# Attention: who writes the 16-bit high parts of q and k

## The chip, the cores and the metric

One core of one Trainium2 chip runs the whole program. The metric is the device time of one execution in microseconds (us), the median of several.

## The reference, cut to what matters

The input `x` has 4 sequences ("images" below, index `b`) of 512 tokens with 288 channels. A first stage rotates it by a matrix that depends on a condition; then come three layers, each with an attention half and an MLP half (the second layer's MLP routes over four experts). The attention half of every layer is:

```python
qkv = h @ W_qkv + b_qkv                     # h: normalized, shifted and scaled x
q, k, v = split into 16 heads of 18 channels
scores = einsum('bhqd,bhkd->bhqk', q * 18 ** -0.5, k)
attn = softmax(scores, axis=-1)
o = einsum('bhqk,bhkd->bhqd', attn, v)
x = x + gate * (o @ W_proj + b_proj)
```

Everything is fp32. Only images 1, 2 and 3 of each layer's attention are touched by the change; the stage before, image 0 and the MLP halves are not.

## The kernel before, in words

**Numbers in two parts.** A product of fp32 numbers is made of 16-bit ones: each operand is split into a high part (its fp16 cast) and a low part (the fp32 value minus the high part, as fp16), and three products are added. For q and k the parts lie in `qk_parts` (`PT` in the code): index 0 of its second dimension is the high part, index 1 the low part. Five tiles `c` = 0 to 4 (`NQK` = 5) hold all q and k heads of an image, 126 or 108 partitions by 512 tokens each.

**How an attention half runs.** Images go one after the other, and each is worked in 16 units `U` = 0 to 15 (four groups of heads by four blocks of keys). In one unit TensorE computes four score tiles (`scores`, line 1208, two at a time), two score tiles for the row maxima of heads that come later (`scores_for_max`, L1191), and the weighted sum of values of the unit before (`weighted`, L1220). ScalarE turns each score tile into exponentials (`exps`, L1075), VectorE takes the maxima (`take_max`, L1306). The next image is prepared beside this: in units 2 to 6 TensorE computes one q/k tile per unit (`qk_tile`, the helper `dense`, L81), seven matmuls. So image b+1's q and k are made while image b is scored; there are 3 x 3 = 9 such stretches of 5 units in the program. Image 0 has its tiles made before its first unit, or in the MLP half before.

**The score ring.** Score tiles and q/k tiles share a ring of three PSUM banks (`NST = 3`, `st0` to `st2`). TensorE may write a bank again only when ScalarE has counted it as read (`s_str`). Per unit the ring takes: two score tiles, the q/k tile (units 2 to 6), two score tiles. `scores` asks for both of its banks before its first matmul.

**What happens to a q/k tile.** ScalarE (`qk`, L1065) reads the PSUM bank twice, with the same bias and scale: once into the high part as fp16, once as fp32 into one of three slots of `v32` (`h_or_qk`). The second read frees the bank. GpSimd (`low`, helper `low_part`, L779) then subtracts: low = fp32 copy minus high part. It frees the slot for ScalarE and lets SyncE send the parts on:

```python
sp.wait_ge(s_lo[b], NK + 2)
stack(sp, b, 1, K_SLOTS[0:4])
sp.wait_ge(s_lo[b], NK + 3)
stack(sp, b, 1, K_SLOTS[4:6])
sp.wait_ge(s_lo[b], NLOW)
stack(sp, b, 0, Q_SLOTS[0:4])
```

(`NK` = 3, `NLOW` = 8; `s_lo[b]` counts the low parts done for image b.) These are 45 DMAs per image (L788) from `qk_parts` into `k_stack` and `q_stack`, of which the score matmuls read. The first stack group of the next image is needed in unit 10, where the maxima of its first head pair begin.

**Order of the work.** Each engine has its own instruction list, written out by hand in the loops over `b` and `U`; nothing reorders it. On GpSimd the order matters in units 2 to 8: the DMAs that put a row of maxima beside q (`max_row`, L968) come ahead of the low part in units 2 and 6; after the last low part (unit 6) comes `tokens_split` (L882 to L886) for the image before, from unit 7 on, whose result TensorE transposes in unit 8 (`by_channel`, L1169). Before ScalarE writes tile 0 of an image into `qk_parts`, it waits until the DMAs that read the image before out of it have landed (nine semaphores in the first layer's image 1, four otherwise).

Of the kernel before, what the change touches and what calls it, by code (L numbers as in the profile page):

```python
# [31 lines left out]
NK, KC = 3, 96  # L32
# [638 lines left out]
HD_ROWS = [len(c) * D for c in CHUNKS]  # L671
# [12 lines left out]
K_DMAS, Q_DMAS = [6, 6, 6, 9], [6, 0, 6, 6]  # L684
NSTK = len(K_DMAS)
NLOW = NK + NQK
# [82 lines left out]
def low_part(eng, T, h, b, r):  # L769

    PT, slot = T["qk_parts"], (NLOW * b + r) % 3
    if r < NK:
        src, hi, lo = T["v32"][0:KCH[r], slot, :], part_of(h, r, 0, slice(0, NTOK)), lo_of(h, r)
        if r == 2:
            src, hi = src[LOW_H], hi[LOW_H]
    else:
        c = r - NK
        src, hi, lo = T["v32"][0:HD_ROWS[c], slot, :], PT[0:HD_ROWS[c], 0, c, :], PT[0:HD_ROWS[c], 1, c, :]
    return eng.tensor_tensor(lo, src, hi, ALU.subtract)  # L779
# [34 lines left out]
def attention_half(nc, io, T, l):  # L814
# [6 lines left out]
    with nc.cleanup_on_exit(), ExitStack() as ctx:  # L821
# [6 lines left out]
        def sem(name):  # L828
# [4 lines left out]
        qkb, bv, bp, gbc, xn, hT, v32, PT, QS, KS = (T["qk_bias"], T["v_bias"], T["proj_bias"], T["gates_att"], T["xn"],  # L833
                                                    T["h_att"], T["v32"], T["qk_parts"], T["q_stack"], T["k_stack"])
# [26 lines left out]
        s_stk, s_q0 = T["s_stk"][l], T["s_q0"][l]  # L861
# [10 lines left out]
        def gathered(key):  # L872

            return MM[key] + 1

        def h_of(b):
            return hT if b < B else T["h_mlp"]
# [12 lines left out]
        def stacked(i, b):  # L890

            return 16 * (K_DMAS[i] * (b + 1) + Q_DMAS[i] * b)
# [4 lines left out]
        @block.sync  # L897
        def _(sp):
            load_w1(sp, io, T["staging"], T["mlp_of"][l][0], T["s_raw"])
            if not prepared:  # L900
                sp.dma_start(qkb[:], io[f"qk_b{l}"]).then_inc(s_qkb_in, 16)
                for par in range(2):
                    for i in range(2):
                        sp.dma_start(KS[64 * par + KS_ROWS:64 * par + KS_ROWS + 1, i, :, :], T["row_one"][:]).then_inc(s_set, 16)
                load_attention_rows(sp, io, T, l, s_small)
                sp.wait_ge(s_lo[0], NK + 2)
                stack(sp, 0, 1, K_SLOTS[0:7])
                sp.wait_ge(s_lo[0], NK + 3)
                stack(sp, 0, 1, K_SLOTS[7:9])
            mlp_loads = load_mlp_rows(sp, io, T, l, s_mlp)  # L910
            for b in range(1, B):
                if b >= 2:
                    sp.wait_ge(s_st, ST["st", b - 2, 15, 3] + 1)
# [6 lines that stand above are left out]
                stack(sp, b, 1, K_SLOTS[6:9])  # L920
                stack(sp, b, 0, Q_SLOTS[4:6])

            sp.wait_ge(s_w, 2)
            load_w2(sp, io, T["staging"], T["mlp_of"][l][0], T["s_raw"])
            sp.wait_ge(s_mlp, mlp_loads)
# [5 lines left out]
        def _(pool):  # L931
            done = Order(pool, s_pool)
# [19 lines left out]
            def low(b, r):  # L952
                if r < NK:
                    pool.wait_ge(s_str, ST["h", b, r] + 1)
                else:
                    pool.wait_ge(s_str, ST["qk", b, r - NK] + 1)
                if r == 2:
                    pool.wait_ge(s_lo[b], 2)
                low_part(pool, T, h_of(b), b, r).then_inc(s_lo[b], 1)
                if r == 2:  # L960
                    pool.wait_ge(s_lo[b], 3)
# [71 lines left out]
        @block.scalar  # L1033
        def _(act):

            def taken(b, r):

                if r >= 3:
                    act.wait_ge(s_lo[b], r - 2)
                elif b > 0:  # L1040
                    act.wait_ge(s_lo[b - 1], NLOW - 2 + r)

            def h_chunk(b, c):
                n = ST["h", b, c]
                if 0 < b < B and c == 0:
                    act.wait_ge(s_mmr, gathered(("v", b - 1, NT - 1)))
                taken(b, c)
                act.wait_ge(s_st, n + 1)
                v, of = (0, b) if b < B else (2, 0)
                for to in (part_of(h_of(b), c, 0, slice(0, NTOK)), v32[0:KCH[c], (NLOW * b + c) % 3, :]):  # L1050
                    a = act.activation(to, st_slots[n % NST][0:KCH[c], :], ACT.Identity, bias=mods[0:KCH[c], l, v, c, of:of + 1],
                                       scale=mods[0:KCH[c], l, v + 1, c, of:of + 1])
                a.then_inc(s_str, 1)

            def qk(b, c):
                M, n = HD_ROWS[c], ST["qk", b, c]
                if b > 0 and c == 0:
                    for i in range(NSTK):
                        act.wait_ge(s_stk[i], stacked(i, b - 1))
                        if b == 1 and Q_DMAS[i]:  # L1060
                            act.wait_ge(s_q0[i], 16 * Q_DMAS[i])
                taken(b, NK + c)
                act.wait_ge(s_st, n + 1)
                for to in (PT[0:M, 0, c, :], v32[0:M, (NLOW * b + NK + c) % 3, :]):
                    a = act.activation(to, st_slots[n % NST][0:M, :], ACT.Identity, bias=qkb[0:M, c:c + 1], scale=QK_SCALE / WS)  # L1065
                a.then_inc(s_str, 1)

            def exps(b, U, hds):
                G = 16 * b + U
                if hds[0] == 0 and G >= 2:  # L1070
                    act.wait_ge(s_av, G - 1)
                for hd in hds:
                    n = ST["st", b, U, hd]
                    act.wait_ge(s_st, n + 1)
                    act.activation(E[:, U % 2, hd, :], st_slots[n % NST][:], ACT.Exp,  # L1075
                                   scale=float(D) ** -0.5 / ROW_ONE).then_inc(s_str, 1)

            def o_group(b, g):
                act.wait_ge(s_av, 16 * b + 4 * g + 4)
                if b >= 2:  # L1080
                    act.wait_ge(s_mmr, gathered(("tok", b - 2, NT - 1)))
                act.activation(oT[:, b % 2, g, :], av[:], ACT.Copy).then_inc(s_oT, 1)  # L1082

            def o_channels(b, t):
                if t >= 2:
                    act.wait_ge(s_mm, MM["proj", b, t - 2] + 1)
                elif b > 0:
                    act.wait_ge(s_mm, MM["proj", b - 1, t + 2] + 1)
                n = ST["chan", b, t]
                act.wait_ge(s_st, n + 1)  # L1090
                act.activation(oP[:, t % 2, :], st_slots[n % NST][:].bitcast(F16)[:, 0:XB], ACT.Copy).then_inc(s_str, 1)

            if not prepared:
                for c in range(NK):
                    h_chunk(0, c)
                act.wait_ge(s_qkb, 1)
                for n in range(NQK):
                    qk(0, n)
            for i in range(2):
                act.activation(V[:, i, :, :, :].rearrange("p t h e -> p (t h) e"),  # L1100
                               ident[:, 0:1].unsqueeze(2).to_broadcast([128, NT * H, 32]), ACT.Identity, bias=1.0,
                               scale=0.0).then_inc(s_ones, 1)
            h_chunk(1, 0)
            for b in range(B):
                for U in range(16):
                    exps(b, U, (0, 1))
                    if U % 4 == 1 and (U > 1 or b > 0):
                        if U > 1:
                            o_group(b, U // 4 - 1)
                        else:  # L1110
                            o_group(b - 1, 3)
                    if U < 2:
                        h_chunk(b + 1, U + 1)
                    if b + 1 < B and 2 <= U < 2 + NQK:
                        qk(b + 1, U - 2)
                    exps(b, U, (2, 3))
                    if b > 0 and U in (8, 10, 12, 14):
                        o_channels(b - 1, (U - 8) // 2)
                    if b + 2 <= B and U == 15:
                        h_chunk(b + 2, 0)  # L1120
            o_group(B - 1, 3)
            for t in range(NT):
                o_channels(B - 1, t)
# [884 lines left out]
```

## Time and profile before

| | us |
|---|---|
| three runs | 1941.75, 1946.73, 1947.29 |
| median | 1946.73 |
| profiled execution, its time | 1948.81 |
| profiled execution, span of its trace | 1947.1 |
| TensorE busy | 1673.3 |
| VectorE busy | 1185.4 |
| ScalarE busy | 1037.5 |
| GpSimd busy | 462.1 |

The time of a run is a little more than the span from the first to the last instruction (1.7 us here). Busy times say how much each engine has to do in all, not which of them waits for which in a given stretch; for that the timeline of a unit has to be read. Engines are called PE (TensorE), PEld (its weight load), DVE (VectorE), ACT (ScalarE), POOL (GpSimd) and SP (SyncE) in the rows. Instructions on ACT overlap by about 0.1 us: their starts lie closer together than the duration of one.

### The profile page before, as it was taken

Reading aid. Unit: us, or ns where it says so; the run is one execution under the profiler, and the core shown is the slowest. Engines: PE = TensorE matmul, PEld = TensorE weight load, DVE = VectorE, ACT = ScalarE, POOL = GpSimd, SP = SyncE. Lnnn points to the kernel's source line nnn. Section 1 sums busy time; section 2 is a strip of 40 time slices with the busy share of each in tenths; the row PEclk is TensorE's granted clock in tenths of the full one; section 3 lists DMA queues with packets and bytes.
Section 4 is the critical chain, followed back from the end, with each engine's and each line's share of the span. In section 5 each row is a group of like instructions: output and inputs, shape, how many; then the busy total and the mean of one; then the engine's idle time right before and its main releaser. Section 6 shows DMA issues by size and latency. Waiting matters only on the chain. (4 is left out here: it accounts for less than half of the span.)

```text
span 1947.1 us, 28399 instructions
## 1 busy us (share of the span) xinstructions
PE 1673.3 (86%) x10090; PEld 807.3 (41%) x10090; DVE 1185.4 (61%) x2547; ACT 1037.5 (53%) x1950; POOL 462.1 (24%) x755
## 2 busy tenths in 40 slices
PE   7899976788876996888876999999999688887798
PEld 2335624223322663323323666666666222232465
DVE  4566634777773674677764774455544676675465
ACT  1311103576773663676774654555556477766454
POOL 1111133325433014325433000000003234353100
PEclk9999998799997998899998999999999799999799
DMA  5130002111101103011102101010101111010000
GB/s 149 34 76 1 1 1 79 44 27 31 38 1 31 50 1 86 21 26 29 38 1 57 60 1 61 1 61 3 33 1 34 52 38 33 18 26 29 1 16 35
DMA packets 43389, 64.49 MB, mean 33 GB/s; under 512 B 12920, under 2 KB 30976, under 8 KB 43250
## 3 DMA queue, kind: packets, MB, share of 16 engines
q1 hardware_dynamic: 38450, 59.82, 11.3%
q0 software_dynamic: 4800, 2.87, 0.6%
q8 instruction: 82, 1.34, 0.3%
q14 instruction: 57, 0.47, 0.1%
HBM read 38.76 MB, written 2.39 MB: 21 GB/s over the span
## 5 line engine op out<-in xcount | busy, mean ns | idle before, releaser
L1306 DVE TENSOR_REDUCE a_minus_max<-a_mx 128x2 f32<-128x1024 f32 x384 | 466.9, 1224 | 186.3 <-PE a_mx L1191 181.7
L1075 ACT ACTIVATE a_exp_scores<-a_st 128x512 f32<-128x512 f32 x768 | 417.2, 598 | 159.1 <-PE a_st L1208 147.3
L1878 DVE TENSOR_TENSOR m_hidden_parts<-m_hidden,m_hidden_parts 128x512 f16<-128x512 f32 x216 | 148.8, 690 | 304.3 <-ACT m_hidden L1691 304.1
L1691 ACT ACTIVATE m_hidden_parts<-m_hidden,mlp_b 128x512 f16<-128x512 f32 x216 | 148.3, 686 | 195.7 <-PE m_hidden L81 195.5
L81 PE MATMUL m_hidden<-h_mlp_parts,w_parts 128*128 128x512 f16 x864 | 216.0, 387 | 19.9 <-PEq L821 19.9
L1752 PE MATMUL m_out<-m_w_even,m_hidden_parts 128*128 128x288 f16 x1728 | 231.6, 286 | 0.0
L1208 PE MATMUL a_st<-q_stack,k_stack 55*128 55x512 f16 x768 | 153.6, 392 | 76.7 <-ACT a_exp_scores L1075 73.5
L1220 PE MATMUL a_av<-a_exp_scores,a_v_with_ones 128*32 128x512 f32 x1536 | 212.5, 628 | 2.5 <-ACT a_o_T L1082 2.5
L1191 PE MATMUL a_mx<-k_stack,q_stack 54*128 54x512 f16 x768 | 156.0, 401 | 53.6 <-DVE a_minus_max L1306 33.1
L1752 PEld LDWEIGHTS m_out<-m_w_even,m_hidden_parts 128*128 128x128 f16 x1728 | 168.7, 98 | 64.2
L1208 PEld LDWEIGHTS a_st<-q_stack,k_stack 55*128 55x128 f16 x768 | 41.9, 93 | 298.5 <-ACT a_exp_scores L1075 194.7
L1691 ACT ACTIVATE m_hidden<-m_hidden,mlp_b 128x512 f32<-128x512 f32 x216 | 147.0, 681 | 0.0
L1615 POOL TENSOR_TENSOR m_ln_rstd<-m_ln_var_eps,minus_half 128x4 f32<-128x4 f32 x11 | 12.3, 1120 | 539.7 <-DVE m_ln_var_eps L1800 539.7
L81 PEld LDWEIGHTS m_hidden<-h_mlp_parts,w_parts 128*128 128x128 f16 x864 | 85.3, 99 | 104.9 <-issue 28.3
L1752 PE MATMUL m_out<-m_w_odd,m_hidden_parts 128*128 128x288 f16 x864 | 115.2, 286 | 0.0
L354 ACT ACTIVATE squares_unused<-qr_rows 64x289 f32<-64x289 f32 (+31 forms) x64 | 26.7, 417 | 155.6 <-DVE qr_rows L554 155.6
L81 PE MATMUL m_hidden<-h_mlp_parts,m_w_odd 128*128 128x512 f16 x432 | 105.0, 379 | 0.0
L968 POOL DMA_DIRECT2D q_stack<-a_minus_max_T x96 | 50.6, 530 | 223.5 <-DVE a_minus_max_T L1315 223.2
L1752 PEld LDWEIGHTS m_out<-m_w_odd,m_hidden_parts 128*128 128x128 f16 x864 | 84.3, 98 | 32.4
L375 PE MATMUL bank<-qr_rows,identity 64*64 64x288 f32 (+42 forms) x128 | 69.8, 647 | 21.8 <-DVE qr_rows L554 17.5
L779 POOL TENSOR_TENSOR qk_parts<-h_or_qk,qk_parts 108x512 f16<-108x512 f32 (+1 forms) x55 | 63.7, 1159 | 103.7 <-ACT h_or_qk L1065 63.7
L311 POOL TENSOR_TENSOR norm<-norm,exponent_half 64x1 f32<-64x1 f32 x64 | 34.7, 543 | 205.8 <-ACT squares_unused L354 205.8
(286 smaller groups left out, 2466.3 us busy)
## 6 DMA issues: line engine op xcount, KB each, us to landing
k_stack<-qk_parts SPq DMA_DIRECT2D x252, 36.0 KB
raw_weights<-in_w SPq DMA_DIRECT2D x6, 1152.0 KB, 5.7
q_stack<-qk_parts SPq DMA_DIRECT2D x108, 54.0 KB
ada_weights<-in_ada_w SPq DMA_DIRECT2D x2, 1944.0 KB, 15.4
raw_weights<-in_w SPq DMA_DIRECT2D x3, 1296.0 KB, 6.2
m_w_raw<-in_w SPq DMA_DIRECT2D x3, 1296.0 KB, 6.5
raw_weights<-in_qkv_w SPq DMA_DIRECT2D x3, 864.0 KB, 5.3
raw_weights<-in_w SPq DMA_DIRECT2D x18, 144.0 KB, 6.2
```

The costliest lines, as they stand in the source:

```text
L81: mm = pe.matmul(out, part_of(lhs, c, l, lhs_cols), part_of(rhs, c, r, rhs_cols), start=(n == 0), stop=(n == len(PASSES) - 1))
L375: pe.matmul(bank[k % 2][0:D0, k:C], pick, AT[:, k:C], start=True, stop=True).then_inc(s_bc, 1)
L779: return eng.tensor_tensor(lo, src, hi, ALU.subtract)
L968: pool.dma_start(QS[64 * par + KS_ROWS:64 * par + KS_ROWS + 1, b % 2, 2 * g:2 * g + 2, :], MT[8 * par:8 * par + 8, k % 2, :]).then_inc(s_m ...
L1075: act.activation(E[:, U % 2, hd, :], st_slots[n % NST][:], ACT.Exp, scale=float(D) ** -0.5 / ROW_ONE).then_inc(s_str, 1)
L1191: mm = pe.matmul(to[:, par * 512:(par + 1) * 512], QS[at0:at0 + KS_ROWS, b % 2, p, t * 128:(t + 1) * 128], KS[at0:at0 + KS_ROWS, b % 2, p, ...
L1208: pe.matmul(to[par][:], KS[64 * par:64 * par + KS_ROWS + 1, b % 2, 2 * g + p, j * 128:(j + 1) * 128], QS[64 * par:64 * par + KS_ROWS + 1, ...
L1220: m = pe.matmul(av[32 * hd:32 * hd + 32, :], V[:, b % 2, j, 4 * g + hd, :], E[:, U % 2, hd, :], start=(j == 0), stop=(j == 3))
L1306: dve.tensor_reduce(MX[:, (4 * b + p // 2) % 2, :].rearrange("p (i j) -> p i j", i=2)[:, :, at0:at0 + 1].squeeze(2), mx_slots[MM[key] % 2] ...
L1691: a = act.activation(to, hb[f % 3][:], ACT.Gelu_apprx_tanh, bias=b1[:, n, f:f + 1], scale=1.0 / WS)
L1752: mm = pe.matmul(ob[t][:, 0:C], Hs[:, a, f % 3, t * 128:(t + 1) * 128], W2[n % 2][:, w, f, :], start=(f == 0 and q == 0), stop=(f == NF - ...
L1878: dve.tensor_tensor(Hs[:, 1, f % 3, :], g32[:, F % 2, :], Hs[:, 0, f % 3, :], ALU.subtract).then_inc(s_hs, 1)
```

## The change

ScalarE no longer writes the high part of q and k for images 1 to 3: it reads the bank once, into the fp32 slot. GpSimd casts that slot into `qk_parts` as fp16, waits for the cast, and subtracts as before. The wait for the DMAs of the image before moves from ScalarE to GpSimd, since GpSimd is now the first to write `qk_parts`. Image 0 in the first layer's attention half keeps its two reads, and so does image 0 of later layers, which is made in the MLP half.

```diff
@@ gpsimd, low(b, r)
                 if r < NK:
                     pool.wait_ge(s_str, ST["h", b, r] + 1)
                 else:
+                    if r == NK:
+                        for i in range(NSTK):
+                            pool.wait_ge(s_stk[i], stacked(i, b - 1))
+                            if b == 1 and Q_DMAS[i]:
+                                pool.wait_ge(s_q0[i], 16 * Q_DMAS[i])
                     pool.wait_ge(s_str, ST["qk", b, r - NK] + 1)
+                    M = HD_ROWS[r - NK]
+                    done(pool.tensor_copy(PT[0:M, 0, r - NK, :], v32[0:M, (NLOW * b + r) % 3, :]))
@@ scalar, qk(b, c)
                 M, n = HD_ROWS[c], ST["qk", b, c]
-                if b > 0 and c == 0:
-                    for i in range(NSTK):
-                        act.wait_ge(s_stk[i], stacked(i, b - 1))
-                        if b == 1 and Q_DMAS[i]:
-                            act.wait_ge(s_q0[i], 16 * Q_DMAS[i])
                 taken(b, NK + c)
                 act.wait_ge(s_st, n + 1)
-                for to in (PT[0:M, 0, c, :], v32[0:M, (NLOW * b + NK + c) % 3, :]):
+                for to in (PT[0:M, 0, c, :],) * (b == 0) + (v32[0:M, (NLOW * b + NK + c) % 3, :],):
                     a = act.activation(to, st_slots[n % NST][0:M, :], ACT.Identity, bias=qkb[0:M, c:c + 1], scale=QK_SCALE / WS)
                 a.then_inc(s_str, 1)
```

ScalarE's list in units 3 to 5 of an image (L1065 writes the two copies, L1075 the exponentials, L1082 a finished group of outputs), before:

```order
L1065 ACTIVATE qk_parts<-a_st,qk_bias 126x512
L1065 ACTIVATE h_or_qk<-a_st,qk_bias 126x512
L1075 ACTIVATE a_exp_scores<-a_st 128x512 x4
L1065 ACTIVATE qk_parts<-a_st,qk_bias 108x512
L1065 ACTIVATE h_or_qk<-a_st,qk_bias 108x512
L1075 ACTIVATE a_exp_scores<-a_st 128x512 x4
L1082 ACTIVATE a_o_T<-a_av 128x512
```

and with the change:

```order
L1067 ACTIVATE h_or_qk<-a_st,qk_bias 126x512
L1077 ACTIVATE a_exp_scores<-a_st 128x512 x4
L1067 ACTIVATE h_or_qk<-a_st,qk_bias 108x512
L1077 ACTIVATE a_exp_scores<-a_st 128x512 x4
L1084 ACTIVATE a_o_T<-a_av 128x512
```

One of five activations per q/k tile is gone, 45 in the program; nothing else moved on this engine.

GpSimd's list from unit 2 to unit 7 of a middle image (the two DMAs are `max_row`, L779 the low parts, the second DMA pair and the last low part are unit 6, L882 begins `tokens_split`), before:

```order
L968 DMA q_stack<-a_minus_max_T 1x8x128 x2
L779 TENSOR_TENSOR qk_parts<-h_or_qk,qk_parts 126x512 x2
L779 TENSOR_TENSOR qk_parts<-h_or_qk,qk_parts 108x512 x2
L968 DMA q_stack<-a_minus_max_T 1x8x128 x2
L779 TENSOR_TENSOR qk_parts<-h_or_qk,qk_parts 108x512
L882 CAST a_o_token_parts<-a_o_normalized 128x288
```

and with the change, from unit 3:

```order
L963 CAST qk_parts<-h_or_qk 126x512
L779 TENSOR_TENSOR qk_parts<-h_or_qk,qk_parts 126x512
L963 CAST qk_parts<-h_or_qk 108x512
L779 TENSOR_TENSOR qk_parts<-h_or_qk,qk_parts 108x512
L963 CAST qk_parts<-h_or_qk 108x512
L779 TENSOR_TENSOR qk_parts<-h_or_qk,qk_parts 108x512
L975 DMA q_stack<-a_minus_max_T 1x8x128 x2
L963 CAST qk_parts<-h_or_qk 108x512
L779 TENSOR_TENSOR qk_parts<-h_or_qk,qk_parts 108x512
L882 CAST a_o_token_parts<-a_o_normalized 128x288
```

A cast stands ahead of each of the five low parts; the DMAs and `tokens_split` keep their places in the list, the latter and the last pair behind more work than before.

## Rows read from the trace of the kernel before

**Rows 1.** The page: busy time of each engine
```profile
PE 1673.3 (86%) x10090; PEld 807.3 (41%) x10090; DVE 1185.4 (61%) x2547; ACT 1037.5 (53%) x1950; POOL 462.1 (24%) x755
```
**Rows 2.** Busy us (x) of PE, PEld, DVE, ACT, POOL; PEclk: units 3 to 6
```profile
425.40:442.50 17.10, 15.41 (x95) 5.21 (x97) 11.15 (x14) 13.87 (x26) 5.64 (x6) 1.00 0.14 34
```
**Rows 3.** Waits, whole program: total us, times, longest
```profile
PE a_st L1208 <- ACT a_exp_scores L1075: 73.5, 142, 1.6
```
**Rows 4.** Timeline of unit 4, image 1, layer 0: start, us, engine, instruction [idle before]
```profile
429.72 0.39 PE L1208 MATMUL a_st<-q_stack,k_stack 55*128 55x512 f16 x2 [0.46 <-ACT a_exp_scores L1075]
430.26 1.50 PE L81 MATMUL a_st<-h_att_parts,w_att_parts 128*108 128x512 f16 x6
...
432.45 1.06 PE L1220 MATMUL a_av<-a_exp_scores,a_v_with_ones 128*32 128x512 f32 x8
433.97 0.39 PE L1208 MATMUL a_st<-q_stack,k_stack 55*128 55x512 f16 x2 [0.46 <-ACT a_exp_scores L1075]
...
432.08 0.69 ACT L1065 ACTIVATE qk_parts<-a_st,qk_bias 108x512 f16<-108x512 f32 x1 [0.80 <-PE a_st L81]
432.66 0.68 ACT L1065 ACTIVATE h_or_qk<-a_st,qk_bias 108x512 f32<-108x512 f32 x1
433.23 2.30 ACT L1075 ACTIVATE a_exp_scores<-a_st 128x512 f32<-128x512 f32 x4
```
**Rows 5.** Timeline, units 8 to 9 of the same image: TensorE where no score waits
```profile
448.73 1.07 PE L1220 MATMUL a_av<-a_exp_scores,a_v_with_ones 128*32 128x512 f32 x8
...
449.73 0.39 PE L1208 MATMUL a_st<-q_stack,k_stack 55*128 55x512 f16 x2
```
**Rows 6.** Timeline: the ends of units 2 and 6, same image
```profile
425.46 0.39 PE L1208 MATMUL a_st<-q_stack,k_stack 55*128 55x512 f16 x2 [0.27 <-ACT a_exp_scores L1075]
...
442.41 0.44 DVE L1287 BATCH_NORM_STATS2 a_ln_stats<-x_tokens 128x6 f32<-128x288 f32 x1
...
442.48 0.39 PE L1208 MATMUL a_st<-q_stack,k_stack 55*128 55x512 f16 x2 [0.25 <-ACT a_exp_scores L1075]
...
443.13 1.23 DVE L1306 TENSOR_REDUCE a_minus_max<-a_mx 128x2 f32<-128x1024 f32 x1 [0.28 <-PE a_mx L1191]
```
**Rows 7.** Groups by line on GpSimd: its casts
```profile
L882 POOL CAST a_o_token_parts<-a_o_normalized 128x288 f16<-128x288 f32 x36 | 15.2, 423 | 67.2 <-DVE a_o_normalized L1335 66.6
...
L92 POOL CAST w_att_parts<-raw_weights 128x1152 f16<-128x1152 f32 x2 | 2.3, 1144 | 0.1
```
**Rows 8.** What touches the tile qk_parts: ns min/median/max; last, its DMAs
```profile
L779 POOL TENSOR_TENSOR qk_parts<-h_or_qk,qk_parts x55: 1152/1157/1176, 368.0 to 1704.5; 108x512 f16<-108x512 f32 x33, 126x512 f16<-126x512 f32 x22
...
DMA to landing us min/median/max: 1.8/2.2/3.5
```
**Rows 9.** Timeline, image 1 of layer 0: GpSimd after unit 6, and its reader
```profile
442.77 1.03 POOL L968 DMA_DIRECT2D q_stack<-a_minus_max_T  x2 [3.94 <-DVE a_minus_max_T L1315]
...
443.81 1.17 POOL L779 TENSOR_TENSOR qk_parts<-h_or_qk,qk_parts 108x512 f16<-108x512 f32 x1
...
445.08 0.42 POOL L882 CAST a_o_token_parts<-a_o_normalized 128x288 f16<-128x288 f32 x1
...
448.35 0.45 PE L1169 MATMUL a_st<-identity,a_o_token_parts 128*128 128x128 f16 x5
```
**Rows 10.** Timeline, image 0 of layer 0: GpSimd, SyncE, and unit 10 on TensorE
```profile
366.94 1.03 POOL L968 DMA_DIRECT2D q_stack<-a_minus_max_T  x2 [4.76 <-DVE a_minus_max_T L1315]
368.03 1.15 POOL L779 TENSOR_TENSOR qk_parts<-h_or_qk,qk_parts 126x512 f16<-126x512 f32 x1
370.12 1.16 POOL L779 TENSOR_TENSOR qk_parts<-h_or_qk,qk_parts 126x512 f16<-126x512 f32 x1 [0.94 <-ACT h_or_qk L1065]
...
371.30 13.34 SPq L788 DMA_DIRECT2D k_stack<-qk_parts  x18
385.96 0.70 SPq L788 DMA_DIRECT2D q_stack<-qk_parts  x1
...
393.05 0.38 PE L1191 MATMUL a_mx<-k_stack,q_stack 54*128 54x512 f16 x2
```

## The prediction

> **What bounds the kernel now.** The page comes first: TensorE is busy 1673 of 1947 us, ScalarE 1038, GpSimd 462 [rows 1]. So ScalarE is no bound on average, and the question is whether it is one where it reads q/k tiles. The busy times of four such units show how dense they are: 17.1 us in which TensorE is busy 15.4 and ScalarE 13.9, at full granted clock, while GpSimd has 5.6 us of work [rows 2]. The waits of the whole program then say that TensorE's score matmuls waited 73.5 us for exponentials, 142 times [rows 3]. The timeline of one unit shows where this arises [rows 4]. The q/k tile's seven matmuls start at 430.26. ScalarE, idle for 0.80 us until they are done, starts its first read at 432.08, the second at 432.66 and the first exponential of the next pair at 433.23. TensorE's next score pair, which needs the bank of that exponential, starts at 433.97, after 0.46 us of idle time. A unit lasts 4.25 us (429.72 to 433.97). It is a closed loop: exponential, score pair and two matmuls for maxima (0.54), the q/k tile (1.7), two reads (0.58 + 0.57), exponential (0.6), and two handovers of 0.1. ScalarE's second read is in it, although ScalarE has idle time in every round.
>
> **What the change removes.** The first read, 45 times (3 layers, 3 images, 5 tiles). With it go 0.58 us of the loop [rows 4]. But TensorE has a floor of its own. Where nothing makes it wait, a score pair starts 1.00 us after `weighted` (448.73, 449.73) [rows 5]; here it starts 1.52 after (432.45, 433.97). So a unit can shrink by 0.52 at most, and the loop would allow 0.58: TensorE takes over as the bound, with 0.06 us to spare, at 3.73 us a unit. By kind of unit:
> - Units 3, 4, 5: idle 0.46 in the row [rows 4], and `weighted`'s modelled end lies 0.06 past its real handover, hence 0.52. 27 such units: 14.0 us.
> - Unit 2: idle 0.27, since the transposed maxima fill part of the gap [rows 6]; plus 0.06, 0.33. Nine units: 3.0 us.
> - Unit 6: idle 0.25, plus 0.06. But VectorE is then next: its statistics end at 442.85, and the next maximum, now at 443.13, can start 0.28 earlier at most [rows 6]. 0.25, nine units: 2.3 us.
>
> Together 19.3 us, 2.1 per image.
>
> **What it adds.** 45 casts on GpSimd of 512 columns, none of which is in the trace. The nearest rows are casts of 288 columns at 0.42 us and of 1152 at 1.14 [rows 7], the bounds from below and above; on the line between them, 0.83 ns a column, 512 columns take 0.61. Since the shape lies between and the slope is all that varies, I take 0.61, and 0.08 for the handover to the subtraction, as after the cast at 445.08. A q/k tile then costs GpSimd 0.69 + 1.16 + 0.08 = 1.93 us per unit of 3.73 (with the upper bound 2.46): it keeps up, with other work in units 7 and later.
>
> The Trainium skill speaks against such a move: GPSIMD Engine Reference, § 4.1 Engine selection, sends elementwise work to VectorE, though it calls GpSimd about line-rate with one input. Its best simple loop there (§ 3.1), 1.8 cycles an element at 1.2 GHz, would make the cast 0.77 us (an estimate from the page) against 0.61 by the rows here; each tile's low part would be 0.16 later, the waits below some 0.3 longer in three images, and the sum about 1 us smaller.
>
> What of this lies on a path:
> - *The bank and the slot.* ScalarE frees the bank after its one read, not after the cast. A slot of `v32` is wanted again three tiles later, some 11 us on. Nothing.
> - *The moved wait.* GpSimd waits in unit 2 for DMAs of the image being scored, with the low parts and everything after them queued behind. Those for image 1 begin at 371.30 [rows 10]; 45 of them at 0.74 (13.34 / 18) take 34 us with the gap before q, so they are out by 407, and unit 2 of image 1 ends at 425.46 [rows 6]. Nothing, as for ScalarE before.
> - *Rows of maxima.* `max_row` keeps its place ahead of the pair in units 2 and 6; before, GpSimd sat idle 3.9 and 4.8 us there [rows 9, 10]. Nothing, though in image 0 the gain of unit 6 may be cut by the landing of these DMAs.
> - *`tokens_split` in images 1 and 2.* Its cast starts at 445.08 and its reader on TensorE at 448.35; the four instructions end at 446.62 [rows 9]. Maxima, and so `max_row`, come 1.9 earlier; then 0.69 more, and the pair ends at 443.8; `tokens_split` ends at 445.4, TensorE wants it at 446.2. It hides, by 0.8.
> - *The stacks.* SyncE starts on k after the second low part (371.30), is busy 13.3 us, waits for the last low part and starts on q at 385.96 [rows 10]. Its sixth q DMA is issued at 389.7 and lands some 2.2 later [rows 8], at 391.9; TensorE asks at 393.05 in unit 10 [rows 10]: 1.1 of slack in image 0. TensorE now arrives 2.1 earlier, at 390.95. The second low part ends later: cast 368.03, low part to 369.9, the next pair from 369.95 to 371.8, 0.5 later than before. SyncE is then the limit, q starts at 385.15 and lands at 391.1: a new wait of 0.2. The same working on the timelines of layers 1 and 2 gives 0.6 and 0.9. In images 1 and 2 the last low part ends at 445.0 [rows 9], so the sixth q DMA lands at about 450.9, while unit 9 begins only at 449.73 [rows 5] and no unit there is shorter than 3.7: at least 2.5 of slack before, and 0.4 after. Sum -1.7 us.
>
> **The sum.** 19.3 - 1.7 = 17.6 us. The profiled execution took 1948.8; less 17.6 that is 1931.2. The median of the three runs is 2.1 lower, so the same sum gives 1929.1 there; I forecast **1930 us**, 0.9% less. A measurement of this kernel can tell about 0.3% (5.8 us) from no change.
>
> **The rivals.**
> - *Partly given back.* The stacks or `tokens_split` come late: if casts cost their upper bound 1.14, unit 10 of image 0 waits some 1.5 to 2.2 and gives back all its gain, and with small stalls elsewhere 8 to 12 us remain: **1938**. For it: slacks of 0.06, 0.2 and 0.8 us are thin. Against: GpSimd's durations hardly vary. Chance 0.14.
> - *No gain.* The bound in these units was TensorE or a queue all along and the read is refilled with idle time: **1947**. Against: TensorE's idle time in every one of these units is put down to an exponential, and the change does remove the read from ScalarE's list. Chance 0.07.
> - *Slower: GpSimd becomes the bound.* From a cast of about 2.6 us on (a pair of 3.9, longer than the unit), the five low parts end so late that unit 10 waits for the q stacks by more than was won. At 3.0 us the last low part of images 1 and 2 ends at 449.6, q lands at 455.6 and TensorE stands 3.2 us; image 0 stands 5.6: 6 x 3.2 + 3 x 5.6 = 36, less 19: **1964**. What could stretch a cast so is waiting for VectorE. Against: GpSimd's 55 subtractions took 1152 to 1176 ns whatever VectorE did beside them [rows 8]. Chance 0.05.
>
> **How the numbers follow.** The forecast has 0.74: 16 to 20 us by the uncertain terms, and 12 to 26 with the bounds of the cast, the noise of 5 us between runs and a loop that gives its full 0.58 (45 x 0.58 = 26). Low end 1921. The high end takes in the partial case: 1939. Beyond it lie the last two cases. Faster by over 0.3%: forecast, and most of the partial case, 0.86. Within: 0.08. Slower: 0.06.
>
> **What would show it.** Right: score pairs in units 3 to 5 start 3.7 us apart with no wait on an exponential; L1065's successor x50 of the fp32 form with 5 of the fp16 form; casts of 0.6 us on GpSimd; attention of images 0 to 2 shorter by 2 us each; a short wait for `q_stack` or `k_stack` DMAs in unit 10 of image 0 only. Wrong: pairs still 4.25 apart (the loop is another), casts over 1 us, or DMA waits in unit 10 of every image.

## The result and the profile after

The changed kernel takes 1932.96 us (median of five runs, 1931.03 to 1938.51), the kernel before 1947.29 beside it (1941.75 to 1955.2). The ratio is 0.9924, 95% interval 0.9897 to 0.9951: faster by 14 us. The profiled executions are 17.8 us apart, 1931.03 against 1948.81.

Busy times of the page, which answer to [rows 1]:

```profile
PE 1666.5 (86%) x10090; PEld 806.7 (42%) x10090; DVE 1186.4 (61%) x2547; ACT 1011.4 (52%) x1905; POOL 488.5 (25%) x800
```

ScalarE has 45 instructions and 26 us less, GpSimd 45 and 26 us more. The groups by line on GpSimd give the new operation, and the waits of the whole program what TensorE waits for:

```profile
L963 POOL CAST qk_parts<-h_or_qk 108x512 f16<-108x512 f32 (+1 forms) x45 | 27.5, 612 | 28.2 <-ACT h_or_qk L1067 27.8
```
```profile
PE a_st L1210 <- ACT a_exp_scores L1077: 56.2, 97, 1.6
...
PE a_st L1210 <- DMA q_stack<-a_minus_max_T: 6.6, 5, 1.5
...
PE a_mx L1193 <- DMA q_stack<-qk_parts: 0.5, 1, 0.5
```

The waits on exponentials went from 142 [rows 3] to 97: 45 fewer, one for each q/k tile. Two waits on DMAs are new or longer; both are taken up below. The timeline of unit 4 of the same image and layer as [rows 4]:

```profile
425.28 0.39 PE L1210 MATMUL a_st<-q_stack,k_stack 55*128 55x512 f16 x2
425.51 0.38 PE L1193 MATMUL a_mx<-k_stack,q_stack 54*128 54x512 f16 x2
425.82 1.50 PE L81 MATMUL a_st<-h_att_parts,w_att_parts 128*108 128x512 f16 x6
...
428.01 1.07 PE L1222 MATMUL a_av<-a_exp_scores,a_v_with_ones 128*32 128x512 f32 x8
429.01 0.39 PE L1210 MATMUL a_st<-q_stack,k_stack 55*128 55x512 f16 x2
```

No row has an idle time behind it any more, and a score pair starts 1.00 us after `weighted`. The stretches of the trace say it for units 3 to 6 together (busy us of PE, PEld, DVE, ACT, POOL, in the columns of [rows 2]); TensorE is busy all of it:

```profile
422.00:436.90 14.90, 14.90 (x95) 5.03 (x93) 10.84 (x12) 11.48 (x21) 8.05 (x10) 1.00 0.12 31
```

Below, the length of a unit is the distance between its first score matmul and that of the next unit, read from the starts of the score matmuls in two traces; that measure separates terms of 0.1 us that the total, with its 5 us between runs, does not. It gives, in us per unit:

| | before | after | times |
|---|---|---|---|
| unit 2, images 1 and 2 | 4.39 | 4.05 | 6 |
| units 3, 4, 5 | 4.25 | 3.73 | 27 |
| unit 6 | 4.25 | 3.93 (once 3.96) | 9 |
| unit 8, images 1 and 2 | 4.00 | 4.48 (4 times); 4.95, 3.63 | 6 |
| unit 10, image 0 | 3.58 | 3.89, 3.58, 4.23 | 3 |

In image 0 the lengths of units 1 and 2 vary against each other; the two units together take 9.04 us before and 8.52, 8.66 and 8.79 after, 0.38 less in the mean. The 4.95 and the 3.63 of unit 8 stand behind a unit 7 that was itself late (4.73 and 4.84 us instead of 3.25), which is taken up below.

Unit 8 is a loss that was not forecast. Its rows in image 1, layer 0, first GpSimd, then VectorE, then TensorE:

```profile
438.29 0.62 POOL L963 CAST qk_parts<-h_or_qk 108x512 f16<-108x512 f32 x1
439.00 1.16 POOL L779 TENSOR_TENSOR qk_parts<-h_or_qk,qk_parts 108x512 f16<-108x512 f32 x1
440.10 0.42 POOL L882 CAST a_o_token_parts<-a_o_normalized 128x288 f16<-128x288 f32 x1
440.60 0.67 POOL L884 TENSOR_TENSOR a_o_token_parts<-a_o_normalized,a_o_token_parts 128x256 f16<-128x256 f32 x1
...
440.64 0.65 DVE L1301 TENSOR_SCALAR a_ln_minus_mean<-a_ln_mean_var 128x4 f32<-128x4 f32 x1
441.33 0.17 DVE L1302 TENSOR_SCALAR a_ln_var_eps<-a_ln_mean_var 128x4 f32<-128x4 f32 x1
441.41 1.22 DVE L1308 TENSOR_REDUCE a_minus_max<-a_mx 128x2 f32<-128x1024 f32 x1
...
441.42 0.39 PE L1210 MATMUL a_st<-q_stack,k_stack 55*128 55x512 f16 x2
442.69 0.39 PE L1193 MATMUL a_mx<-k_stack,q_stack 54*128 54x512 f16 x2 [0.88 <-DVE a_minus_max L1308]
```

L1301 negates four means per partition. It starts 0.04 us after GpSimd's subtraction and ends 0.02 after it: 0.65 us, where its twin L1302 takes 0.17. The maximum behind it starts later by that 0.48 us, and TensorE waits for that maximum. What a tile's rows say of all twelve executions of this instruction, before and after:

```profile
L1299 DVE TENSOR_SCALAR a_ln_minus_mean<-a_ln_mean_var x12: 169/170/181, 319.9 to 1707.2; 128x4 f32<-128x4 f32 x12
```
```profile
L1301 DVE TENSOR_SCALAR a_ln_minus_mean<-a_ln_mean_var x12: 169/408/661, 319.0 to 1691.1; 128x4 f32<-128x4 f32 x12
```

Six of the twelve are long, those of images 1 and 2.

### The profile page after: what moved, and what is told of

It is laid out like the page before. It is cut to its first block and busy times, and to the rows that moved or that the text cites. A ratio compares the mean times of both kernels' runs of the same rounds, so it can differ in the third digit from the quotient of the medians.

```text
span 1929.3 us, 28402 instructions
## 1 busy us (share of the span) xinstructions
PE 1666.5 (86%) x10090; PEld 806.7 (42%) x10090; DVE 1186.4 (61%) x2547; ACT 1011.4 (52%) x1905; POOL 488.5 (25%) x800
## 5 line engine op out<-in xcount | busy, mean ns | idle before, releaser
L375 PE MATMUL bank<-qr_rows,identity 64*64 64x288 f32 (+42 forms) x128 | 69.8, 647 | 21.9 <-DVE qr_rows L554 17.6
L81 PE MATMUL a_st<-h_att_parts,w_att_parts 128*126 128x512 f16 (+1 forms) x300 | 76.5, 392 | 3.4 <-DVE h_att_rest L779 3.2
```

The lines of the kernel that those rows point to most:

```text
L81: mm = pe.matmul(out, part_of(lhs, c, l, lhs_cols), part_of(rhs, c, r, rhs_cols), start=(n == 0), stop=(n == len(PASSES) - 1))
L375: pe.matmul(bank[k % 2][0:D0, k:C], pick, AT[:, k:C], start=True, stop=True).then_inc(s_bc, 1)
```

## The experiments

All are made from the changed kernel unless said otherwise. Where only one run was made, the trace and not the time carries the verdict. **Theory:** ScalarE's second read was in the loop, TensorE is the bound without it, and the cast costs only what it delays in units 7 to 10. **Rivals:** the cast costs time in the loop itself; the loop's bound is still on ScalarE; the loss in unit 8 is the late DMAs and not the small VectorE instruction.

### The cast left out

```diff
-                    done(pool.tensor_copy(PT[0:M, 0, r - NK, :], v32[0:M, (NLOW * b + r) % 3, :]))
```

> The changed kernel without GpSimd's 45 casts, so the high parts of q and k of images 1 to 3 are never written (their values are left out of the computation's truth; every read, subtraction, DMA and matmul still runs). Theory: the casts cost nothing in units 2 to 6 and something later, so units 3 to 5 stay at 3.73 us, unit 8 of images 1 and 2 goes back from 4.48 to 4.00 (six times), unit 10 of image 0 loses its waits of 0.31 and 0.65 in layers 0 and 2; together about 4 us, span 1925.5, plus or minus 3 us for single late DMAs. Rival (casts are free, the 0.48 in unit 8 is only VectorE being reached in another order): unit 8 stays at 4.48, span 1929.

It took 1925.2 us, with 1944.65 for the kernel before beside it. Units 2 to 6 are as in the changed kernel to 0.01 us (4.05, then 3.73, 3.72, 3.72, 3.93 in images 1 and 2), but for one unit 3 of 3.77 and for unit 2 of image 0 in layers 1 and 2, where units 1 and 2 together stay within 0.14. Unit 8 of images 1 and 2 is back at 3.99 in five of six (the sixth, 3.64, follows a late unit 7 of 4.75), unit 10 of image 0 at 3.58, and all twelve small instructions are short. VectorE in the same place (lines are one lower):

```profile
440.67 0.37 DVE L1296 BATCH_NORM_AGGREGATE a_ln_mean_var<-a_ln_stats 128x2 f32<-128x6 f32 x4
441.07 0.17 DVE L1300 TENSOR_SCALAR a_ln_minus_mean<-a_ln_mean_var 128x4 f32<-128x4 f32 x1
```

GpSimd's subtraction L884 began at 440.35 there and was over when L1300 came. So the cast costs the loop nothing, and its price lies in units 8 and 10.

### The cast added to the kernel before

The kernel before, with the cast into a buffer that nobody reads:

```diff
+        junk16 = sb("cast_unused", [7 * D, NTOK], F16)
...
                     pool.wait_ge(s_str, ST["qk", b, r - NK] + 1)
+                    M = HD_ROWS[r - NK]
+                    done(pool.tensor_copy(junk16[0:M, :], v32[0:M, (NLOW * b + r) % 3, :]))
```

> The kernel before, ScalarE still reading each q/k bank twice, with the 45 casts added on GpSimd into a buffer that nobody reads. Theory: the loop is ScalarE's, the casts lie beside it: units 3 to 5 stay at 4.25 us. Each tokens_split starts some 0.6 us later, so that its two-input subtraction (0.67 us) now lies over VectorE's small tensor_scalar instructions of unit 7; if these wait for GpSimd, unit 8 of images 1 and 2 grows from 4.00 by about 0.35 and one of the small instructions takes 0.4 to 0.65 us instead of 0.18: span 1949. Rival (no such waiting between the two engines): unit 8 stays at 4.00, all small ones stay under 0.2, span 1947. If GpSimd were the bound, units 3 to 5 would be over 4.25.

1951.89 us. Units 3 to 5 stay at 4.26, 4.25 and 4.25: a cast alone neither helps nor hurts there, so the gain is the read's. Unit 8 of images 1 and 2 is longer in all six, but by 0.16 and not by 0.35. The rows show why the size differs:

```profile
445.78 0.67 POOL L885 TENSOR_TENSOR a_o_token_parts<-a_o_normalized,a_o_token_parts 128x256 f16<-128x256 f32 x1
...
446.13 0.34 DVE L1302 TENSOR_SCALAR a_ln_minus_mean<-a_ln_mean_var 128x4 f32<-128x4 f32 x1
446.50 0.17 DVE L1303 TENSOR_SCALAR a_ln_var_eps<-a_ln_mean_var 128x4 f32<-128x4 f32 x1
```

VectorE comes 0.35 us into the subtraction here, 0.04 in the changed kernel; both times it ends with the subtraction (446.45 and 446.47; 441.27 and 441.29). The small instruction pays what is left of GpSimd's, here less than the 0.4 to 0.65 us expected. Six times 0.16 is 1 us of the 7.2 by which the run is above the kernel before beside it; the other 6 were not followed up. Its trace is only 3.1 us longer than the trace of the kernel before.

### Half a read

ScalarE reads 256 of the 512 columns, so that the loop has some 0.2 us more to spare.

```diff
+                    w = NTOK if b == 0 else NTOK // 2
+                    a = act.activation(to[:, 0:w], st_slots[n % NST][0:M, 0:w], ACT.Identity, bias=qkb[0:M, c:c + 1], scale=QK_SCALE / WS)
```

> The changed kernel, with ScalarE's one read of each q/k bank of images 1 to 3 cut to 256 of 512 columns (the other half of q and k is left out). The read gets about 0.2 to 0.27 us shorter. Theory (TensorE is now the bound in units 3 to 5): they stay at 3.73 us, span within 2 us of 1929 but for single late DMAs. Rival (the loop through ScalarE still binds): units 3 to 5 fall to about 3.5, 27 x 0.25 = 7 us less, 1922.

1936.88 us. ScalarE and TensorE in unit 4:

```profile
431.63 0.47 ACT L1068 ACTIVATE h_or_qk<-a_st,qk_bias 108x256 f32<-108x256 f32 x1 [0.79 <-PE a_st L81]
432.00 1.07 ACT L1078 ACTIVATE a_exp_scores<-a_st 128x512 f32<-128x512 f32 x2
```
```profile
429.28 0.39 PE L1211 MATMUL a_st<-q_stack,k_stack 55*128 55x512 f16 x2 [1.24 <-DMA q_stack<-a_minus_max_T]
...
433.00 0.39 PE L1211 MATMUL a_st<-q_stack,k_stack 55*128 55x512 f16 x2
```

The exponential follows the read by 0.37 us instead of 0.59, and the unit still lasts 3.72. TensorE is the bound of units 3 to 5; ScalarE has nothing more to give there. The first row's 1.24 us is one of the late DMAs told of at the end. The time missed what was expected, 1929, by 8 us. Against the first trace of the changed kernel none of that lies in the score units (727.9 and 728.2 us from the first to the last of each layer, summed); the rest of the program, which has no part in the edit, is 6.1 us longer.

### The statistics one unit later

```diff
-                    if b + 2 <= B and U == 7:
+                    if b + 2 <= B and U == 8:
                         mean_var(b + 2)
```

> The changed kernel, with VectorE's mean and variance (four aggregates and two small tensor_scalar instructions) moved from the end of unit 7 to the end of unit 8, where GpSimd has no two-input instruction under way. Theory (the small tensor_scalar waits for GpSimd's subtraction to end): unit 8 of images 1 and 2 falls from 4.48 to about 4.00, unit 9 grows by at most 0.1, both small ones take under 0.2; 2.5 us less, span 1926.5. Rival (the 0.48 belong to VectorE's own queue, wherever the six instructions stand): the delay moves to unit 9, which grows by 0.4 or more, and the sum stays, 1929.

1925.68 us. Unit 8 is at 3.63 or 3.64 in all six, two of them behind a late unit 7: in the other four not only the 0.48 is won back but 0.36 more than expected, which the statistics had cost before the change too. In unit 10 of image 0 more becomes a wait for the stacks (4.05, 4.06, 4.55). VectorE and TensorE, image 1, layer 0:

```profile
441.80 1.23 DVE L1308 TENSOR_REDUCE a_minus_max<-a_mx 128x2 f32<-128x1024 f32 x1 [0.24 <-PE a_mx L1193]
```
```profile
442.65 0.39 PE L1210 MATMUL a_st<-q_stack,k_stack 55*128 55x512 f16 x2
443.08 0.39 PE L1193 MATMUL a_mx<-k_stack,q_stack 54*128 54x512 f16 x2
```

TensorE's 0.88 us wait for the maximum is gone. With nothing done to any DMA, that settles unit 8: it was VectorE's chain ahead of the maximum.

### The two again, timed

The changed kernel as it is, then the statistics one unit later.

> The changed kernel once more, to see what of its trace repeats. Theory: units 2 to 6 (3.94 or 4.05, 3.73, 3.72, 3.72, 3.93 us) and unit 8 of images 1 and 2 (4.48) repeat to 0.02 us; the longer unit 7s (+1.4 to +1.6, four times) are late landings of the row-of-maxima DMAs that meet an instruction fetch and move to other units or vanish; ratio to the kernel before about 0.992. Rival: the long unit 7s are part of the change and come again in the same four places.

> The changed kernel with VectorE's mean and variance at the end of unit 8, timed. From its first trace (unit 8 of images 1 and 2 at 3.64 against 4.48, unit 10 of image 0 longer by 0.2 to 0.5): 6 x 0.84 - 1 = 4 us less than the changed kernel, ratio to the kernel before about 0.990. Rival: the gain is within the noise of the clock, 0.992.

The changed kernel: 1927.79 us (1924.95 to 1933.07), before 1947.87, ratio 0.9909 (0.9889 to 0.9929). With later statistics: 1928.36 (1918.33 to 1932.25), ratio 0.9897 (0.9876 to 0.9919). The intervals overlap, and the second median is even 0.6 us the higher: at most 5 us less in six unit 8s, some of it given back in unit 10, cannot be told from the total. In the repeated trace units 2 to 6 of images 1 and 2 are those of the first to 0.02 us but for one unit 3 (4.68, a late DMA). Three unit 8s of images 1 and 2 are 4.47 or 4.48 and three are 3.63 or 3.64, each of these behind a late unit 7. Unit 10 of image 0 is 3.87, 3.90, 4.26.

There are three late unit 7s instead of four. One is in a new place; the other two, image 1 of layers 1 and 2, are where two of the first four were. So this run does not put the rival out. The one in layer 1 is there in all eight traces with the change, and in neither of the two traces with ScalarE's two reads. Whether the change makes them is taken up at the end.

### The same change on the tiles of h

The reads of `h` (L1058, two per tile) have the same form, so the first two of its three tiles get a cast on GpSimd too, together with the later statistics. GpSimd also takes over a wait: for the matmuls that still read the buffer it now writes first.

```diff
@@ gpsimd, low(b, r)
                 if r < NK:
+                    if r == 0 and b < B:
+                        pool.wait_ge(s_mmr, gathered(("v", b - 1, NT - 1)))
                     pool.wait_ge(s_str, ST["h", b, r] + 1)
+                    if r < 2:
+                        done(pool.tensor_copy(part_of(h_of(b), r, 0, slice(0, NTOK)), v32[0:KCH[r], (NLOW * b + r) % 3, :]))
@@ scalar
-                for to in (part_of(h_of(b), c, 0, slice(0, NTOK)), v32[0:KCH[c], (NLOW * b + c) % 3, :]):
+                for to in (part_of(h_of(b), c, 0, slice(0, NTOK)),) * (b == 0 or c >= 2) + (v32[0:KCH[c], (NLOW * b + c) % 3, :],):
```

> As e6, and GpSimd also casts the high parts of the normalized rows' chunks 0 and 1 (units 15 and 0), ScalarE reading those banks once. Theory (the same loop binds there: TensorE's second score pair waits for ScalarE): unit 15 (4.56) and unit 0 (4.58) fall by about 0.5 each, 7 units per layer, 10 us less than e6, ratio 0.985. Rival (these units are bound by the chunk's way through ScalarE and GpSimd to the first q/k tile): they shrink, but unit 2 gives it back, ratio 0.990.

1915.22 us (1910.14 to 1916.21), ratio 0.9832 (0.9812 to 0.9851), 13 us less than with the later statistics alone, where 10 were expected. The gain is not where it was expected: unit 15 stays at 4.56, and unit 0 of images 1 to 3 gives it all, from 4.58 (4.56 in image 3) to 3.62 (3.60), about 1 us instead of 0.5. Unit 1 stays at 4.00 there and unit 2 of images 1 and 2 at 4.05, so nothing is given back. In image 0, unit 0 is shorter by 0.67, but units 0 to 2 together by only 0.0, 0.8 and 0.2.

### The third tile too, and q ahead in SyncE's list

As before, with `r < 3` and `c >= 3`, and SyncE's list reordered:

```diff
-                sp.wait_ge(s_lo[b], NK + 3)
-                stack(sp, b, 1, K_SLOTS[4:6])
                 sp.wait_ge(s_lo[b], NLOW)
-                stack(sp, b, 0, Q_SLOTS[0:4])
+                stack(sp, b, 0, Q_SLOTS[0:2])
+                stack(sp, b, 1, K_SLOTS[4:6])
+                stack(sp, b, 0, Q_SLOTS[2:4])
```

> As e7, with chunk 2 cast by GpSimd as well (unit 1), and with SyncE issuing the first q stacks ahead of the third k group. Theory: chunk 2's low part comes no later (a read of 0.66 less, a cast of 0.7 more), unit 1 (3.99) falls by 0.3, twelve times, and unit 10 of image 0 loses up to 0.4 of its wait: 4 us less than e7, ratio 0.983. Rival: the first q/k tile in unit 2 waits for chunk 2's low part some 0.5 us longer in nine units, which takes it back: as e7.

1911.27 us (1907.5 to 1913.85), ratio 0.9815 (0.9795 to 0.9835): the best here, though its interval overlaps that of the kernel ahead of it. Unit 1 falls to 3.34 in images 1 to 3, but unit 2 of images 1 and 2 rises from 4.05 to 4.72 and takes all of it back. TensorE's row names the new wait:

```profile
417.40 1.51 PE L81 MATMUL a_st<-h_att_parts,w_att_parts 128*126 128x512 f16 x6 [0.71 <-POOL h_att_rest L779]
```
```profile
415.51 0.61 POOL L958 CAST h_att_rest<-h_or_qk 96x512 f16<-96x512 f32 x1 [1.65 <-ACT h_or_qk L1062]
416.20 1.14 POOL L779 TENSOR_TENSOR h_att_rest<-h_or_qk,h_att_rest 32x512 f16<-32x512 f32 x1
```

Here the cast stands between ScalarE's read and a matmul that waits for the result, and the 0.69 us show in full. In image 3, which has no q/k tile in unit 2, the gain of unit 1 stays, and in image 0 units 1 and 2 together are shorter by 0.5, 1.2 and 1.6. Unit 10 of image 0 goes from 4.03, 4.12 and 4.46 in the kernel ahead to 3.58, 3.58 and 3.79. The first two stand behind late unit 7s (4.21 us), which alone would end the wait, as in layer 1 of the changed kernel. Layer 2 has none: there q ahead of k in SyncE's list can have taken 0.67 us of the wait, of which unit 11 gives back 0.35 (3.11 instead of 2.76). The two edits of this run were not tried apart.

## Why the prediction was right

The forecast was 1930 us, 0.9914 of the median before; both timings have that in their interval.

- *The loop and its new bound.* Right, to 0.01 us: 3.73 forecast for units 3 to 5 and measured. The half read shows that the floor is TensorE's.
- *Unit 2.* 0.33 forecast, 0.34 measured in images 1 and 2, 0.38 in image 0 with unit 1 taken in.
- *Unit 6.* 0.25 forecast, 0.32 measured. VectorE did not limit it; the full idle time of TensorE went. In image 0 unit 7 waits for the row of maxima, as suspected (0.13 longer in layer 0), but unit 8 is 0.11 shorter for it.
- *The cast.* 0.61 us and a handover of 0.08 forecast; 0.612 and 0.09 measured. The estimate from the Trainium skill (GPSIMD Engine Reference, § 3.1), 0.77, is not borne out for this shape: the line through [rows 7] was.
- *The stacks.* 0.2, 0.6 and 0.9 forecast in unit 10 of image 0; 0.31, 0 and 0.65 measured. The zero is behind a late unit 7 and was 0.32 in the repetition: right in place, too high in layers 1 and 2 (1.3 in the repetition against 1.7). Images 1 and 2 have no such wait, as forecast.
- *`tokens_split`.* **This step failed.** "It hides, by 0.8" asked only whether its reader on TensorE is late. It is not. But the later `tokens_split` now runs beside a VectorE instruction that it blocks. That is a term of -2.9 us (6 x 0.48, where no unit 7 is late) with no place in the sum. The Trainium skill's rule (SBUF — State Buffer, § Who interferes with whom) was quoted and applied only to the instructions beside the casts, the reductions and statistics; the `tensor_scalar`, which the Trainium skill counts there among those that can take the shared ports, was two units further on, beside a subtraction that the casts had pushed. The trace agrees with the Trainium skill that one instruction waits until the other is over.
- *Rows of maxima.* **Put at nothing, and probably not nothing.** `max_row` starts 0.29 us into unit 7 before (442.77 in [rows 9], 442.48 in [rows 6]) and 0.61 after, with the cast or without it, because unit 6 is shorter by the 0.32 between them and VectorE's maxima do not move forward with TensorE. GpSimd's idle time, which the prediction looked at, says nothing of this; what shrinks is the time between the landing and its reader. Units 7 and 8 of images 1 and 2 together are longer than before by 5.6 us in the first trace and by 4.2 in the repetition, where `tokens_split` alone would make it 2.9.

With what was measured for each term the sum is 9 x 2.25 = 20.3, less 1.3 for the stacks and 2.9 for unit 8: 16.1 us instead of 17.6, and 1 to 4 us less with the late unit 7s of the two traces. The five runs gave 14.3, the repetition 20.1, both differences of medians. That the profiled executions are 17.8 us apart, close to the forecast's 17.6, is partly luck: in the units of attention the trace is 13.6 us shorter, four late unit 7s among them that are 6 us too long, and outside them, where the change does nothing, it is 4.1 us shorter too. The trace before has a late DMA of its own there, 1.8 us in a unit 11.

Two rivals are out: *no gain* by units 3 to 5, *GpSimd the bound* by the cast's 0.61 us. *Partly given back* did not come the way it was meant, by stacks and `tokens_split` being read late, but 4 to 6 us were given back in units 7 and 8 by ways that it did not name.

## What to carry to other kernels

An engine that is half idle over the program can still be in the loop that sets a unit's length: follow one closed loop through the timeline, add up its members, and compare with the floor of the next engine; here that gave units 3 to 5 to 0.01 us. When work is added to one engine, ask for each instruction that it pushes not only who reads its result, but what now runs beside it on an engine that may have to wait for it. When a stretch gets shorter, ask which DMA is now issued nearer to its reader. The same edit is free where the added step has slack (q/k tiles, the first two tiles of `h`) and is paid in full where the next reader is already waiting (the third, in images 1 and 2).

## What the runs showed of the hardware

**A tiny VectorE instruction waits out a GpSimd subtraction.** The 128x4 `tensor_scalar` took 0.17 us alone, 0.34 when it came 0.35 us into GpSimd's 0.67 us subtraction, and 0.65 when it came 0.04 into it. In all 24 such cases of four traces it ended 0.02 to 0.03 us after the subtraction, so it paid what was left of it. In the kernel before it came 0.1 us into a subtraction of 0.25 us, ended 0.02 to 0.03 after that too, and lost next to nothing (0.17 to 0.18 us). GpSimd's subtraction did not change by it (0.67 each time). Only this one size of a VectorE instruction was seen beside it.

**A small DMA lands late when a block of instructions is fetched beside it.** In the changed kernel four of twelve unit 7s are 1.4 to 1.6 us longer, all waiting for the row of maxima. One of them, and the DMA queues in the stretch before it (packets, MB, share of 16 engines):

```profile
809.67 1.02 POOL L975 DMA_DIRECT2D q_stack<-a_minus_max_T  x2 [3.31 <-DVE a_minus_max_T L1317]
...
813.40 0.39 PE L1210 MATMUL a_st<-q_stack,k_stack 55*128 55x512 f16 x2 [1.51 <-DMA q_stack<-a_minus_max_T]
```
```profile
q8 instruction: 1, 0.02, 2.3%
```

One packet of 16 KB started on that queue at 811.18 and took 1.10 us; the last packets of the row's DMA came at 812.27. The page counts 82 such packets in the program. Over all ten traces, 32 of 120 unit 7s have such a packet 2.0 to 2.7 us after their start. Of these, 23 are longer than the same unit elsewhere by about 1.0 to 1.6 us, and of the 88 others none is by more than 0.8. Most of the packets' places shift from run to run.

Which of the 32 are late goes by the change. In images 0 to 2 of the eight traces with one read per q/k bank, 20 of 20 are; in those of the kernel before and of the one with casts beside its two reads, 0 of 6. In image 3, which the change does not touch, 3 of 6 are. What differs is when the DMAs of the row are issued. With two reads they start 0.29 and 0.80 us into the unit, with one read 0.61 and 1.12. The row's first DMA in image 1, layer 0, where unit 7 begins at 436.66:

```profile
437.27 1.02 POOL L975 DMA_DIRECT2D q_stack<-a_minus_max_T  x2 [3.31 <-DVE a_minus_max_T L1317]
```

Where nothing disturbs them they have landed 2.4 to 2.8 us into the unit with two reads and mostly 2.6 to 3.0 with one. The packets of the six harmless cases started at 2.29 to 2.37, when the row was nearly in. So the change does not make the fetches, but it seems to move the row into their way: some two or three times per execution, 1.0 to 1.6 us each, of which the unit 8 behind it gives 0.84 back in most cases where the statistics are still at the end of unit 7. This is a coincidence in time over many cases; no run here moved the packets or the row on purpose, so the cause is argued and not shown. The Trainium skill (Runtime: NRT & Kernel Launch, § Instruction fetch mechanics) describes fetches of 16 KiB and calls their cost mostly hidden. Here a small transfer beside such a packet came 1.0 to 1.6 us late; what the fetching engine pays, no run here shows.
